# New engine orders for two attention stages and the last stage of a four-stage kernel

### What is the reference?

```python
x = x + jnp.tanh(g_xattn[0]) * _L0_xattn_ref(_layernorm(x, axis=-1), ctx_1024, ...)   # 16 heads of 16, rope on q and k
x = x + jnp.tanh(g_ffn[0]) * _L0_ffn_ref(_layernorm(x, axis=-1), ...)                # 8 experts, the best 2 of each row
x = x + jnp.tanh(g_xattn[1]) * _L1_xattn_ref(_layernorm(x, axis=-1), ctx_1024, ctx_1024, ...)  # 16 heads, gated
x = x + jnp.tanh(g_ffn[1]) * _L1_ffn_ref(_layernorm(x, axis=-1), ...)                # quantised, conv of 3 taps, silu, quantised

def _L0_xattn_ref(x, context, Wq, Wkv, Wo, bo):
    ...
    attn = jnp.einsum('bhqd,bhkd->bhqk', q, k) * scale
    attn = jax.nn.softmax(attn, axis=-1)
    out = jnp.einsum('bhqk,bhkd->bhqd', attn, v)
    out = out.transpose(0, 2, 1, 3).reshape(B, Nq, C)
    return out @ Wo + bo

def _L0_ffn_ref(x, w_router, w1, w2, w3):
    ...
    scores = jax.nn.softmax(xf @ w_router.T, axis=-1)
    expert_weights, expert_indices = jax.lax.top_k(scores, K)
    ...
```

### What was edited?

The lists of pieces of all engines in the first attention, the second attention and the last stage are put in another order, and many pieces move to another step of the pipeline. The arithmetic is the same. The experts' stage keeps its lists.

- First attention: 11 pipeline steps deep instead of 9 in the written-out end. The low half of the context (`cl`) is made by GpSimd, not VectorE, and the sum of the two one-hot choices (`both`) by VectorE, not GpSimd. The transposes of the two row halves of the attention output go to two PSUM banks (`ps_d` and `ps_c`), not both to `ps_d`; the transpose of the normalised output (`oT`) goes to `ps_d`, not `ps_b`, and moves up from `at(5)` to `at(4)`. The copies `raw` move from `at(3)` to `at(4)`, and the first two score products of the row maxima (`ms1`, `ms0`) from the end of a step to the head of the next. The two scatters of a batch for the same choice share one counter.
- Second attention: 8 steps instead of 7. The second gather has a step of its own. The normalisation of the context (`cn`) goes from GpSimd to VectorE; the gate, the row maxima and the context's transposes change PSUM banks.
- Last stage: 7 steps instead of 6, other orders in all lists.

The diff, cut to its core:

```diff
-def landed(eng, sems, batch):
+def landed(eng, sems, batch, parts=1):
     if batch is not None:
-        eng.wait_ge(sems[batch.par], 16 * (batch.half + 1))
+        eng.wait_ge(sems[batch.par], 16 * parts * (batch.half + 1))
...
# first attention
-            filled(eng, step, 9, 12, also)
+            filled(eng, step, 11, 12, also)
...
# GpSimd
-                b = at(8)
-                if b is not None:
-                    dve7.wait(gp, b, "eis")
-                    nc.gpsimd.tensor_tensor(both[:, :, :], is_k[:, 0, :, :], is_k[:, 1, :, :], ALU.add).then_inc(gp8.sem, 1)
...
                         nc.gpsimd.indirect_dma_start(sent[:, :], bass.IndirectOffsetOnAxis(ap=slot[:, b.par, t, 0:1], axis=0),
-                                                     e_xn[:, b.par, t, :], None).then_inc(e_sent[0][t][b.par], 16)
+                                                     e_xn[:, b.par, t, :], None).then_inc(e_sent[0][b.par], 16)
...
+                    act0.wait(gp, b, "ch")
+                    nc.gpsimd.tensor_tensor(cl[:, :, :], ca[:, b.par, :, :], ch[:, :, :], ALU.subtract).then_inc(gp0.sem, 1)
...
# VectorE, at(7)
+                    dve7.wait(dve, b, "eis")
+                    nc.vector.tensor_tensor(both[:, :, :], is_k[:, 0, :, :], is_k[:, 1, :, :], ALU.add).then_inc(dve7.sem, 1)
...
-                    nc.vector.tensor_tensor(cl[:, :, :], ca[:, b.par, :, :], ch[:, :, :], ALU.subtract).then_inc(dve0.sem, 1)
...
# TensorE: ranks of the routing; the row halves' transposes; the row maxima's first products
                 b = at(8)
                 if b is not None:
-                    gp8.wait(pe, b, "eboth")
+                    dve7.wait(pe, b, "eboth")
...
+                b = at(4)
+                if b is not None:
+                    freed(pe, (dve8, at(8), "efound"), (dve0, at(1), "rope_q"), (dve7, at(8), "ewh"), (act7, at(8), "exf"), (dve4, at(5), "of1"))
                     for g in range(H // GH):
-                        last = nc.tensor.transpose(ps_d[:, g * P:(g + 1) * P], raw[:, g, 1 * P:2 * P], ident[:, :])
+                        last = nc.tensor.transpose(ps_c[:, g * P:(g + 1) * P], raw[:, g, 1 * P:2 * P], ident[:, :])
                     last.then_inc(pe4.sem, 1)
...
-                b = at(1)            # end of the list
+                b = at(2)            # head of the list
                 if b is not None:
-                    act1.wait(pe, b, "q2a")
+                    act2.wait(pe, b, "q2a")
                     for j in range(2):
                         last = nc.tensor.matmul(ps_m[:, 1, j * 2 * S:(j + 1) * 2 * S], q2[0:96, b.par, 2 + j, 0 * P:1 * P],
...
# second attention
-            stepped(eng, step, 7, 8)
+            stepped(eng, step, 8, 8)
...
-                    nc.gpsimd.tensor_scalar(cn[0:S, :], ca[0:S, b.par, :], mv[0:S, NT, 0:1], rstd[0:S, b.par, NT:NT + 1], ALU.subtract, ALU.mult).then_inc(gp1.sem, 1)
+                    nc.vector.tensor_scalar(cn[0:S, :], ca[0:S, b.par, :], mv[0:S, NT, 0:1], rstd[0:S, b.par, NT:NT + 1], ALU.subtract, ALU.mult).then_inc(dve1.sem, 1)
...
# last stage
-            stepped(eng, step, 6, 8)
+            stepped(eng, step, 7, 8)
```

More of the change, by code:

```diff
@@ new lines, in step @@
+                b = at(8)
+                if b is not None:
+                    gp7.wait(act, b, "edr")
+                    nc.scalar.activation(e_ex[:, :, :], drop[:, :, :], ACT.Exp).then_inc(act8.sem, 1)
+                b = at(2)
+                if b is not None:
+                    pe3.wait(act, at(4), "pv1")
+                    nc.scalar.activation(v1[0:S, b.par, :, 0:HD], ps_a[0:S, D:2 * D].rearrange("p (h d) -> p h d", d=HD), ACT.Copy).then_inc(act2.sem, 1)
+                b = at(4)
@@ L996, in step @@
                     last.then_inc(pe2.sem, 1)
+                b = at(5)
+                if b is not None:
+                    act5.wait(pe, b, "ot")
+                    freed(pe, (act2, at(2), "q2a"), (act2, at(2), "k2b"), (dve5, at(6), "fin"))
+                    for t in range(NT):
+                        last = product(ps_b[:, t * D:(t + 1) * D], terms(ot, slice(t * P, (t + 1) * P), wo))
+                    last.then_inc(pe5.sem, 1)
+                b = at(3)
+                if b is not None:
+                    act3.wait(pe, b, "ex7")
+                    for j in range(2):
+                        last = nc.tensor.matmul(ps_e[0:S, 1, j * N:(j + 1) * N], k2[:, b.par, 2 + j, :], q2[:, b.par, 1, :],
+                                                start=True, stop=True)
+                    last.then_inc(pe3.sem, 1)
+                    act3.wait(pe, b, "ex4")
+                    for j in range(2):
+                        last = nc.tensor.matmul(ps_e[0:S, 0, j * N:(j + 1) * N], k2[:, b.par, 12 + j, :], q2[:, b.par, 6, :],
+                                                start=True, stop=True)
+                    last.then_inc(pe3.sem, 1)
+                b = at(2)
+                if b is not None:
                     dve2.wait(pe, b, "top4")
@@ L1031, in step @@
                     last.then_inc(pe2.sem, 1)
+                b = at(3)
+                if b is not None:
+                    act3.wait(pe, b, "ex1")
+                    for j in range(2):
+                        last = nc.tensor.matmul(ps_e[0:S, 1, j * N:(j + 1) * N], k2[:, b.par, 10 + j, :], q2[:, b.par, 5, :],
+                                                start=True, stop=True)
+                    last.then_inc(pe3.sem, 1)
+                b = at(1)
+                if b is not None:
+                    act1.wait(pe, b, "k_hi2")
+                    dve1.wait(pe, b, "k_lo")
+                    freed(pe, (dve5, at(5), "fin"), (act2, at(2), "q2a"), (act2, at(2), "k2b"))
+                    for c in range(NP):
+                        last = nc.tensor.transpose(ps_b[0:96, c * S // 2:(c + 1) * S // 2].bitcast(BF16), kx[0:S, c, :], identb[0:S, 0:S])
+                    last.then_inc(pe1.sem, 1)
+                b = at(2)
+                if b is not None:
                     dve2.wait(pe, b, "top6")
@@ L1037, in step @@
                     last.then_inc(pe2.sem, 1)
+                b = at(7)
+                if b is not None:
+                    act7.wait(pe, b, "exf")
+                    for t in range(NT):
+                        last = product(ps_c[:, t * E:(t + 1) * E], [(e_xf[:, c, t * P:(t + 1) * P], router[:, c, :]) for c in range(KC)])
+                    last.then_inc(pe7.sem, 1)
                 b = at(3)
@@ L1040, in step @@
                     act3.wait(pe, b, "ex6")
+                    for g in (0, 1):
+                        for j in range(GH):
+                            last = nc.tensor.matmul(ps_e[j * VW:(j + 1) * VW, 0, (g % 2) * N:(g % 2 + 1) * N],
+                                                    v1[0:S, b.par, GH * g + j, :], probs[0:S, GH * g + j, :], start=True, stop=True)
+                    last.then_inc(pe3.sem, 1)
+                    act3.wait(pe, b, "ex5")
                     for g in (2, 3):
@@ L1045, in step @@
                     last.then_inc(pe3.sem, 1)
-                    for g in (0, 1):
-                        for j in range(GH):
-                            last = nc.tensor.matmul(ps_e[j * VW:(j + 1) * VW, 0, (g % 2) * N:(g % 2 + 1) * N],
-                                                    v1[0:S, b.par, GH * g + j, :], probs[0:S, GH * g + j, :], start=True, stop=True)
-                    last.then_inc(pe3.sem, 1)
                 b = at(0)
@@ L1092, in step @@
                     last.then_inc(pe2.sem, 1)
+                b = at(4)
+                if b is not None:
+                    dve4.wait(pe, b, "of0")
+                    freed(pe, (act2, at(1), "q2b"), (dve4, b, "of0"))
+                    last = transposed(ps_d, of)
+                    last.then_inc(pe4.sem, 1)
+                b = at(2)
+                if b is not None:
                     for j in range(2):
@@ new lines, in step @@
+                if b is not None:
+                    pe1.wait(act, b, "cT")
+                    for c in range(KC):
+                        last = nc.scalar.activation(ct[:, c, :], ps_b[:, c * S:(c + 1) * S], ACT.Identity,
+                                                    bias=affine[:, 3 * KC + c:3 * KC + c + 1], scale=affine[:, 2 * KC + c:2 * KC + c + 1])
+                    last.then_inc(act2.sem, 1)
+                b = at(4)
+                if b is not None:
+                    pe3.wait(act, b, "sc2")
+                    nc.scalar.activation(probs[0:S, 4:6, :].rearrange("p h n -> p (h n)"), ps_e[0:S, 0, :],
+                                         ACT.Exp, scale=SCALE).then_inc(act4.sem, 1)
+                    pe3.wait(act, b, "sc5")
+                    nc.scalar.activation(probs[0:S, 10:12, :].rearrange("p h n -> p (h n)"), ps_e[0:S, 1, :],
+                                         ACT.Exp, scale=SCALE).then_inc(act4.sem, 1)
@@ L1307, in step @@
+                b = at(2)
+                if b is not None:
```

(107 more changed lines are left out.)

1388 lines of the change are left out of this document (611 added, 777 removed).

### Where does the old version spend its time?

One profiled execution on the slowest core, in us unless ns is written; L12 is line 12 of the kernel. 1 busy time (PEld: TensorE's weight loads), 2 busy tenths in 40 slices (PEclk: granted clock), 3 DMA queues, 4 the chain that ended last, 5 costly groups with the idle time before them and its releaser, 6 DMA issues. The chain is left out here.

```text
span 2058.1 us, 52279 instructions
## 1 busy us (share of the span) xinstructions
PE 1769.9 (86%) x16125; PEld 1462.9 (71%) x16125; DVE 1469.5 (71%) x4237; ACT 1433.3 (70%) x2753; POOL 1028.2 (50%) x1359
## 2 busy tenths in 40 slices
PE   4889999999836999999994899999999578888886
PEld 2667777677625998999993678788887356666665
DVE  5888989888724334433331889889888499999995
ACT  5888889888713444444441777777777399999997
POOL 3356767676551332422225777777774043333331
PEclk8999999999967999999996999999999899999999
DMA  5415333333224425222223455555452112111121
GB/s 165 160 48 164 102 106 124 104 104 101 83 72 125 138 86 87 86 86 86 86 86 79 105 109 122 109 112 119 109 120 66 53 49 64 61 61 61 62 69 43
DMA packets 190557, 194.16 MB, mean 94 GB/s; under 512 B 33184, under 2 KB 180128, under 8 KB 189408
## 3 DMA queue, kind: packets, MB, share of 16 engines
q1 hardware_dynamic: 165856, 157.88, 25.6%
q0 software_dynamic: 24576, 34.62, 8.2%
HBM read 118.13 MB, written 74.30 MB: 93 GB/s over the span
## 5 line engine op out<-in xcount | busy, mean ns | idle before, releaser
L1896 POOL TENSOR_TENSOR e_h_lo<-e_h 128x256 bf16<-128x256 f32 (+1 forms) x213 | 138.5, 650 | 332.4 <-DVE e_h L2010 332.4
L2010 DVE TENSOR_TENSOR e_h<-e_s,e_ps_ab 128x256 f32<-128x256 f32 (+1 forms) x213 | 89.3, 420 | 275.0 <-ACT e_s L1919 275.0
L2071 PE MATMUL e_ps_ab<-e_xt_hi,k_w_hi 128*128 128x256 bf16 (+1 forms) x852 | 233.1, 274 | 0.2 <-DVE e_xt_lo L2004 0.2
L2071 PE MATMUL e_ps_ab<-e_xt_hi,k_w_lo 128*128 128x256 bf16 (+1 forms) x852 | 232.9, 273 | 0.0
L2071 PE MATMUL e_ps_ab<-e_xt_lo,k_w_hi 128*128 128x256 bf16 (+1 forms) x852 | 232.8, 273 | 0.0
L1919 ACT ACTIVATE e_s<-e_ps_ab 128x256 f32<-128x256 f32 (+1 forms) x213 | 81.4, 382 | 148.3 <-PE e_ps_ab L2071 148.2
L1926 ACT ACTIVATE e_yo<-e_ps_y,e_xe 128x256 f32<-128x256 f32 x142 | 59.5, 470 | 112.8 <-PE e_ps_y L2071 112.8
L2242 POOL TENSOR_TENSOR f_y<-f_y,f_tmp 128x510 f32<-128x510 f32 x32 | 40.4, 1264 | 180.8 <-DVE f_y L2346 180.8
L2466 PE MATMUL f_ps_h<-f_qh,p_arena 128*128 128x256 bf16 x512 | 120.2, 277 | 9.8 <-DVE f_y L2425 2.8
L2466 PE MATMUL f_ps_h<-f_ql,p_arena 128*128 128x256 bf16 x512 | 120.2, 277 | 0.0
L1285 POOL DMA_INDIRECT a_xa<-back_rows,a_where x64 | 108.3, 1692 | 16.5 <-issue 16.5
(11 more groups left out here) (434 smaller groups left out, 6667.8 us busy)
## 6 DMA issues: line engine op xcount, KB each, us to landing
e_xe<-sent_rows SPq DMA_DIRECT2D x71, 272.0 KB, 2.8
back_rows<-e_yo SPq DMA_DIRECT2D x71, 256.0 KB, 2.1
x_rows<-a_x SPq DMA_DIRECT2D x64, 256.0 KB
a_xa<-in_x SPq DMA_DIRECT2D x32, 256.0 KB, 4.5
p_arena<-in_xT SPq DMA_DIRECT2D x32, 256.0 KB
a_xr<-in_x SPq DMA_DIRECT2D x32, 256.0 KB
a_xa<-x_rows SPq DMA_DIRECT2D x32, 256.0 KB, 3.2
x_rows<-a_xa SPq DMA_DIRECT2D x32, 256.0 KB
```

The lines of the kernel that those rows point to most:

```text
L1896: nc.gpsimd.tensor_tensor(h_lo[0:k, b.par, c, :], h[0:k, b.par, c, :], h_hi[0:k, b.par, c, :], ALU.subtract).then_inc(mg.sem, 1)
L2010: nc.vector.tensor_tensor(h[0:k, b.par, c, :], s[0:k, c, :], ps_ab[0:k, c, N:2 * N], ALU.mult).then_inc(mh.sem, 1)
L2071: last = nc.tensor.matmul(to, left, right, start=(i == 0), stop=(i == len(terms) - 1))
```

### What were the times without the change?

| what | before |
|---|---|
| median of 3 runs | 2062.05 us (2058.0 to 2063.91) |
| the profiled execution, its own time | 2059.97 us |
| its span in the trace | 2058.1 us |
| TensorE (PE) busy | 1769.9 us, 86% |
| VectorE (DVE) busy | 1469.5 us, 71% |
| ScalarE (ACT) busy | 1433.3 us, 70% |
| GpSimd (POOL) busy | 1028.2 us, 50% |

### What was predicted before the run?

It took cross-engine order and waits to bound the first attention, TensorE the second and ScalarE the last stage. Loop 11, emptying 11 and other filling and emptying 3 made 25 us off 2062: 2037 us, between 2000 and 2064.

### What happened to the run time?

The edit saved 3.2% of the run time.

The changed kernel takes 1996.57 us (median, 1992.14 to 1998.41) beside 2062.08 us for the kernel before (2058.0 to 2066.87, measured in the same rounds): a ratio of 0.9679 with a 95% interval of 0.9665 to 0.9693, so 65 us or 3.2% faster. The span of the profiled execution went from 2058.1 to 1995.1 us.

A forecast was written before the change was run, and what follows sets the result against it.

The forecast's parts named there:

- The first attention's loop: First attention's steady steps: a third of TensorE's idle time comes back, about 2.7 us in 100, 11 us in all.
- The engine moves: First attention: VectorE, near its end, gives one subtraction away and gets a tiny sum; no separate size for the loop.
- The emptying of the first attention: First attention's end: VectorE makes the sum of choices at once, saving 11 of TensorE's 18.5 us of waiting.
- The second attention: Second attention's steady state: TensorE shows 100 of 100 us and no matmul is taken away, so nothing gained.
- The last stage: Last stage's steady state: ScalarE works 160 of 160 us and no activation is taken away, so nothing gained.
- its filling and emptying and those of the second attention together: Start and end of the second attention and last stage: only these can move there, 3 us together.
- The other side: Second attention: tighter order costs TensorE 5%, 22 us; first attention gives back only 10; 2074 us; slower overall 0.19.

### Why the direction was right and the size was wrong

The prediction was 25 us less, 2037 us; measured were 65 us less. More than half of it, 38 us, is the first attention, and there the main cause is that with the new order of the lists TensorE no longer waits for the other engines: in the loop the waits fell from 1.26 to 0.11 us a step and the step from 16.13 to 15.08 us, which makes 27 us up to the last full step.

- **The first attention's loop, 11 us expected, 27 measured.** The step that failed is the share of the idle time that would come back. The prediction saw TensorE idle 8 us in 100, saw that the largest wait was that for the copy of the query (q), and expected a third of the idle time back from untying it. It named the mechanism rightly but priced it as one wait among many that stay. TensorE's busy time rose from 91.9 to 97.8 of 100 us, so nearly three quarters of the idle time came back, and of the waits that the trace names all but a tenth went. The runs show why a single wait was the wrong unit. With the transpose of the attention's output put back into its old bank and place, the changed kernel waits for the copy of q again, 10.1 us in 19 steps, its step is 15.76 us and it takes 2013.9 us: this piece is needed. With that piece alone in the kernel before, the step stays at 16.13 us, because a wait of 10.9 us for the next user of the new bank takes the place of the old one. Two further pieces on top (16.31 and 16.37 us) pass the wait on again, and with a fourth, the exchange of two score products, the step falls to 15.89 us. These four pieces give 0.24 of 1.05 us a step. How the rest is spread over the list, and what the exchange alone would give, is not shown.
- **The engine moves.** The prediction named one as relief for VectorE (one subtraction given to GpSimd) and put no number to it. It had the wrong sign: with the subtraction put back on VectorE the changed kernel takes 1991.9 us, 5 us less, and a step 14.81 instead of 15.08 us. The 0.41 us that VectorE gave away came back as a slower subtraction of its own, 839 ns where it takes 452 with the move undone. With the context's normalisation of the second attention back on GpSimd (together with the first attention's moves) that stage's step was only 0.09 us longer.
- **The emptying of the first attention, 11 us expected, 8.8 to 11.3 measured** (by where one lets it begin). The number came out, the price behind it only in part. TensorE's wait of 18.5 us for the sum of choices fell to 4.6 us. With the sum back on GpSimd (and the two other moves undone) the wait is 17.9 us, and the stretch takes 118.1 us instead of 111.4. So the sum's move is worth 6.7 us, where the prediction counted 11 for it; the rest came from the new order there, which the prediction did not count, and that the two add up to its 11 us is luck. The wait of ScalarE for the scatters' landings stayed at 14.3 us (15.0 before), as the prediction said it would.
- **The second attention, nothing expected in its steady state, 11 us measured there, 18 in all.** Here the step that failed is the reading "TensorE shows 100 of 100 us, so it is full". It showed 100 of 100 afterwards too, and did 1015 products in 100 us instead of 957. The idle time stood at the weight loads: they waited 1.64 us a step before and 0.81 after. One part of this is shown: before, wide weights (96 columns) followed 32-column ones twice a step behind the value products, and now once. A small product added to the changed kernel so that it makes one such passage more lengthened the step by 0.24 us, and the same product at a place with no passage by 0.04 us; the stage took 9.4 and 2.8 us more. So a passage costs about 7 of the 18 us. The waits for VectorE that went with it, 4.8 and 4.6 us in 22 steps, are of the size of the rest of the steps' gain (11.0 - 22 x 0.20 = 6.6 us), but no run undid them alone. Another 7.1 us came ahead of and behind these steps, in the filling and the emptying; their cause was not tested.
- **The last stage.** It was right that nothing comes from its steady state: ScalarE works 200 of 200 us there, and a step takes 12.4 us in both kernels. The stage gave 5.8 us all the same. For its filling and emptying and those of the second attention together the prediction counted 3 us; measured were 5.8 and 7.1, with no run to say why.
- **The other side, a second attention tied tighter (2074 us),** did not come: VectorE there went from 89.6 to 95.1 of 100 us and TensorE lost nothing.

With the measured sizes the prediction's terms would read 27 (loop) + 11 (emptying) + 18 (second attention) + 6 (last stage) + 1 (experts) = 63 us, the difference of the two spans.

### What carries over to other kernels?

In a pipeline of engines that each work through a list in order, price a new order by all idle time of the engine that sets the pace, as a bound: here the step less TensorE's waits stayed at 14.8 to 15.2 us in eight of nine kernels. Do not count on a single unblocked wait: here the first three pieces gave nothing, since the next thing that TensorE needed, a shared bank or an exponential, held it up for as long. A matmul row of 100 of 100 us did not mean that there was no room: look at the products done per 100 us and at what the weight loads wait for. And when an operation is moved to relieve an engine, look afterwards whether that engine's other operations kept their durations.

### What did the runs show of the hardware?

- In the second attention a load of wide weights behind 32-column ones waited 0.41 us, 22 times in 22 steps; within the 32-column groups, bf16 transposes among f32 products included, no such wait showed. The other way round the rows differ: the first 32-column group behind wide weights waited 0.39 us, the 32-column transposes behind wide ones did not, so that wait may have another cause. The Trainium skill, page "TensorEngine Tiling (Array Packing)", section "Key Properties", states that a change of tiling mode drains TensorE; the trace agrees as far as these waits go, if going from 32-column to wider weights is such a change, which no run here shows apart. Of the 0.41 us, 0.20 us showed in the step.
- A small subtraction moved off VectorE, which was busy 94 of 100 us, onto GpSimd, busy 81, lengthened the step by 0.27 us. Only 0.11 us of that were waits of TensorE that the trace names. With the move, another subtraction of VectorE took 839 ns on average, and 452 ns with the move undone (414 in the kernel before).
